# The end of a graph attention stage: scaling, residual and row statistics in whole passes in place of a loop over row blocks

## The chip, the core and the metric

The kernel runs on one core of a Trainium2 chip. The core has a matrix engine (TensorE, PE in the profile, with its weight loads as PEld), a vector engine (VectorE, DVE), an activation engine (ScalarE, ACT), GpSimd (POOL) and SyncE (SP), which issues transfers. Each engine runs its own list of instructions; they meet only at semaphores. The metric is the device time of one execution in microseconds, less is better.

## What is computed

Four layers act on `x`, 6250 nodes with 256 features, each on the layer-normed rows, each added back to `x`:

```python
x = x + _L0_gnn_ref(_layernorm(x), edge_index, W, a_l, a_r)       # graph attention, 4 heads of 64
x = x + _L0_ffn_ref(_layernorm(x)[None], W_ih, W_hh, ...)[0]      # LSTM over the 6250 rows, one after another
x = x + _L1_gnn_ref(_layernorm(x), edge_weight, weight, bias, edge_index, 2)   # weighted sum over edges
x = x + _L1_ffn_ref(_layernorm(x)[None], gamma, beta, Wr, ...)[0] # 8 experts, two of them for each row
```

The part that matters here is the end of the first layer and the norm that the second begins with:

```python
ex = jnp.exp(e - m[row])
denom = jax.ops.segment_sum(ex, row, num_segments=N)
out = jax.ops.segment_sum((ex / denom[row])[:, :, None] * h[col], row, num_segments=N)
x = x + out.reshape(N, H * F)
m = jnp.mean(x, axis=-1, keepdims=True); v = jnp.var(x, axis=-1, keepdims=True)
y = (x - m) / jnp.sqrt(v + 1e-05)
```

## The kernel before

Rows are held 128 at a time, one to a partition; the 6250 rows make NB = 49 such row blocks. `X` holds all of `x` on chip as 128 x 49 x 256 float32. `B` is a large shared buffer; in the attention its view `acc` (128 x 49 x 260) collects, for each row, 256 sums of weighted neighbours (4 heads of 64) and 4 sums of weights.

The program is a row of stages, each a block in which every engine has its own code. A block ends with a barrier: no engine starts the next stage before all have come to the end of this one. The order within an engine is the order in which the code is written, and waits on semaphores are written out by hand. The stages are: sorting of the edges, the table of transformed rows, the maxima of attention, the weighted sums of attention, the recurrence (one step for each of 6250 rows, in a loop of 24 turns of 256 steps and a remainder), the sums behind it, the second graph layer with its gathers, and the experts.

The change is at the end of the attention's stage, on VectorE alone. After the last sum is added to `acc` (line 670), VectorE turns the four weight sums of all rows into factors `den` (lines 718 and 719). Then a loop runs over the 49 row blocks (line 720), with five VectorE instructions in each turn:

- line 723 multiplies the block's 256 sums by the factors, one factor for 64 columns;
- line 724 adds the result to `X`;
- line 124, in the helper `row_stats`, takes the statistics of the block's rows (BN_STATS, 6 numbers for a row);
- line 126 turns them into mean and variance in `mv1` (BN_AGGR);
- line 128 copies these two numbers to the block's place in `MV`.

The block's number is in a register, so addresses and semaphore values are computed by register instructions in front of them. `do` and the helper `stand` put a wait behind nearly each instruction: the next one starts once the last one's result is written. After the loop, line 728 adds the epsilon to the 49 variances of each partition, and the stage's barrier follows. The recurrence's stage begins with the loads of its weights (lines 815 to 818, SyncE), the square root of the variances (line 824, ScalarE), the first block's norm on GpSimd (lines 871 to 875) and the scaling of the weights on VectorE (lines 976 to 993).

The instructions of the recurrence (lines 899 to 913 on TensorE, 1003 to 1018 on VectorE) are not touched. In each step TensorE, VectorE and ScalarE wait for one another in a ring. The loop over its 256-step turns is at line 789 (`all_blocks`).

Of the kernel before, what the change touches and what calls it, by code (L numbers as in the profile page):

```python
# [21 lines left out]
ALU = mybir.AluOpType  # L22
# [3 lines left out]
P = 128  # L26
N = 6250
D = 256
KD = D // P
NB = -(-N // P)  # L30
# [5 lines left out]
NHEAD, FH = 4, 64  # L36
# [41 lines left out]
def build(nc, x, src, dst, ew, W, a_l, a_r, W_ih, W_hh, b_ih, b_hh, W_lin, b_lin, fw, bw,  # L78
          Wg, bg, gamma, beta, Wr, br, W1, b1, W2, b2, out):
    top = ExitStack()  # L80
    with top:
        def sb(name, shape, dt=F32, ctx=top):
            return ctx.enter_context(nc.sbuf_tensor(name, shape, dt))

        def sem(name):
            return top.enter_context(nc.semaphore(name))

        v, s, g, m = nc.vector, nc.scalar, nc.gpsimd, nc.tensor.matmul
# [9 lines left out]
        X = sb("X", [P, NB, D])  # L98
        B = sb("B", [P, NB * MW])
        acc = B[:, :].rearrange("p (b w) -> p b w", w=MW)  # L100
# [7 lines left out]
        MV = sb("MV", [P, NB, 2])  # L108
# [7 lines left out]
        def stand(e, semaphore, value):  # L116


            e.wait_ge(semaphore, value)
            e.sem_inc(stood[e.engine], 1)  # L120

        def row_stats(e, c, b):

            c.up(v.bn_stats(stat6[:, 0, :], X[:, bass.ds(b, 1), :].rearrange("p b d -> p (b d)")))
            stand(e, c.sem, c.now)
            c.up(v.bn_aggr(mv1[:, :], stat6[:, 0, :]))
            e.wait_ge(c.sem, c.now)
            c.up(v.tensor_copy(MV[:, bass.ds(b, 1), :].rearrange("p b d -> p (b d)"), mv1[:, :]))
            e.wait_ge(c.sem, c.now)
# [6 lines left out]
        def blk(t, b):  # L136
            return t[:, bass.ds(b, 1), :].rearrange("p b d -> p (b d)")


        st = ExitStack()  # L140
        with st:
# [42 lines left out]
            with nc.Block() as block:  # L184
                @block.sync
                def _(e):
                    full = (NB - 1) * P
                    e.wait_ge(s1_set, 1)
                    e.dma_start(src_i[0:P - 1, :], src[0:(P - 1) * EC].rearrange("(p j) -> p j", j=EC)).then_inc(s1_ld[0], 16)
                    e.dma_start(src_i[P - 1:P, 0:ELAST], src[(P - 1) * EC:E].rearrange("(p j) -> p j", p=1)).then_inc(s1_ld[0], 16)  # L190
                    for f, o, a in ((1, dst_i, dst), (2, ew_f, ew)):
                        e.dma_start(o[0:P - 1, :], a[0:(P - 1) * EC].rearrange("(p j) -> p j", j=EC)).then_inc(s1_ld[f], 16)
                        e.dma_start(o[P - 1:P, 0:ELAST], a[(P - 1) * EC:E].rearrange("(p j) -> p j", p=1)).then_inc(s1_ld[f], 16)
                    e.dma_start(X[:, 0:NB - 1, :], x[0:full, :].rearrange("(b p) d -> p b d", p=P)).then_inc(s1_x, 16)
                    e.dma_start(X[0:LAST, NB - 1, :], x[full:N, :]).then_inc(s1_x, 16)
                    e.wait_ge(s1_pad, 2)
                    e.dma_start(sorted_d.rearrange("(p t) f -> p (t f)", p=P), pad_rec[:, :, :].rearrange("p t f -> p (t f)")).then_inc(s1_padded, 16)

                    e.wait_ge(s1_x, 32)
                    e.wait_ge(s1_padded, 16)  # L200
# [114 lines left out]
        st = ExitStack()  # L315
# [121 lines left out]
        def registers(e, name):  # L437
            return [e.alloc_register(f"{name}_{j}") for j in range(G)]
# [6 lines left out]
        def lo(i, j):  # L445
            return SE[:, bass.ds(i * G + j, 1), 0].bitcast(F32)
# [19 lines left out]
        def early(i, n):  # L466
            return isinstance(i, int) and i < n

        def over(i, n):
            return isinstance(i, int) and i >= NG - n  # L470

        st = ExitStack()
# [87 lines left out]
        st = ExitStack()  # L560
        with st:
# [3 lines left out]
            hotT = [sb(f"hotT{q}", [P, G, P], ctx=st) for q in range(2)]  # L565
            z = [sb(f"z{q}", [P, G, NHEAD], ctx=st) for q in range(2)]
            den = sb("den", [P, NB, NHEAD], ctx=st)
            s4_hot = sem("s4_hot")
            s4_T = sem("s4_T")
            s4_hotT = sem("s4_hotT")  # L570
# [10 lines left out]
            with nc.Block() as block:  # L581
# [75 lines left out]
                @block.vector  # L657
                def _(e):
                    regs = registers(e, "sum_block")

                    def mark(i, q):
                        for j in range(G):
                            v.tensor_scalar(hot[q][:, j, :], iota_row[:, :], lo(i, j), None, ALU.is_equal).then_inc(s4_hot, 1)

                    def take(i, j, first, blocks):
                        e.wait_ge(s4_sum, i * G + j + 1)
                        if not (first and j == 0):
                            e.wait_ge(s4_acc, i * G + j)
                        b = blocks[j]
                        v.tensor_tensor(blk(acc, b), blk(acc, b), bS[j][:, 0:MW], ALU.add).then_inc(s4_acc, 1)  # L670

                    def score(i, q):
                        p = q % 2
                        look = bL[p][:, 0:G * 8].rearrange("p (g f) -> p g f", g=G)
                        arrived(e, 1, i, q)
                        e.wait_ge(s4_look, i + 1)
                        v.tensor_tensor(z[p][:, :, :], look[:, :, 0:NHEAD], rows[q][:, :, D:MW], ALU.add).then_inc(s4_z, 1)
                        e.wait_ge(s4_z, i * 4 + 1)
                        v.scalar_tensor_tensor(z[p][:, :, :], z[p][:, :, :], 0.2, z[p][:, :, :], ALU.mult, ALU.max).then_inc(s4_z, 1)
                        e.wait_ge(s4_z, i * 4 + 2)  # L680
                        v.tensor_tensor(z[p][:, :, :], z[p][:, :, :], look[:, :, NHEAD:2 * NHEAD], ALU.subtract).then_inc(s4_z, 1)
                        e.wait_ge(s4_z, i * 4 + 3)
                        v.tensor_scalar(z[p][:, :, :], z[p][:, :, :], 0.0, None, ALU.min).then_inc(s4_z, 1)

                    for i in range(AHEAD):
                        mark(i, i)
                    score(0, 0)

                    def body(i, q, first, last):
                        p = q % 2  # L690
                        if not first:
                            blocks = blocks_of(e, regs, i - 1)
                        e.wait_ge(s4_exp, i + 1)
                        hr, hm = (t[:, :, 0:D].rearrange("p g (h f) -> p g h f", h=NHEAD) for t in (rows[q], msg[p]))
                        for j in range(G - 1):
                            v.tensor_tensor(hm[:, j, :, :], hr[:, j, :, :],
                                            msg[p][:, j, D:MW].rearrange("p (h o) -> p h o", o=1).to_broadcast([P, NHEAD, FH]), ALU.mult).then_inc(s4_msg, 1)
                        if not first:
                            for j in range(G):
                                take(i - 1, j, early(i, 2), blocks)  # L700
                        if not last:
                            score(i + 1, (q + 1) % DEEP)
                        if not over(i, AHEAD):
                            mark(i + AHEAD, (q + AHEAD) % DEEP)
                        if last:
                            blocks = blocks_of(e, regs, i)
                            for j in range(G):
                                take(i, j, False, blocks)
                    groups(e, body)
                    e.wait_ge(s4_acc, NT)  # L710

                    c = Count(s4_end)

                    def do(ins):
                        c.up(ins)
                        e.wait_ge(c.sem, c.now)

                    do(v.tensor_scalar(den[:, :, :], acc[:, :, D:MW], 0.5, None, ALU.max))
                    do(v.reciprocal(den[:, :, :], den[:, :, :]))
                    with e.Fori(0, NB) as b:  # L720
                        c.enter(b, 5)
                        hb = blk(acc, b)[:, 0:D].rearrange("p (h f) -> p h f", h=NHEAD)
                        do(v.tensor_tensor(hb, hb, blk(den, b).rearrange("p (h o) -> p h o", o=1).to_broadcast([P, NHEAD, FH]), ALU.mult))
                        c.up(v.tensor_tensor(blk(X, b), blk(X, b), blk(acc, b)[:, 0:D], ALU.add))
                        stand(e, c.sem, c.now)
                        row_stats(e, c, b)
                    c.leave(NB)
                    v.tensor_scalar(rs_t[:, :], MV[:, :, 1], EPS, None, ALU.add)


# [4 lines left out]
        st = ExitStack()  # L735
# [287 lines left out]
        st = ExitStack()  # L1023
# [151 lines left out]
        st = ExitStack()  # L1175
# [92 lines left out]
        st = ExitStack()  # L1268
# [49 lines left out]
        st = ExitStack()  # L1318
        with st:
# [341 lines left out]
            with stB:  # L1661
                xe = [sb(f"xe{q}", [P, D], ctx=stB) for q in range(2)]
                xT = [sb(f"xT{q}", [P, KD, P], ctx=stB) for q in range(2)]
                hb = [sb(f"hb{q}", [P, HID], ctx=stB) for q in range(2)]
# [253 lines left out]
```

## Time and profile before

| | |
|---|---|
| median of 3 runs | 18385.97 us (18375.93 to 18386.25) |
| the profiled execution | 18372.57 us |
| its span, first to last instruction | 18370.6 us |
| TensorE, VectorE, ScalarE, GpSimd busy | 67%, 59%, 39%, 19% of the span |
| granted TensorE clock, mean over the span | 0.622 of full speed |

A page of the profile gives busy times as shares of the whole span, then the span in 40 slices of 459 us each, with the busy share and the granted TensorE clock in tenths, and the costliest groups of instructions. The other views are asked of the same trace: a timeline lists instructions in order of their start; a view by line groups them with their mean length; a view of waits names who waited for whom; a view of windows gives each engine's busy time within a stretch. Names are the program's tiles, and L723 is line 723 of the kernel before. A name with q behind the engine (PEldq) is that engine's own sequencer.

### The profile page before, as it was taken

Reading aid. Unit: us, or ns where it says so; the run is one execution under the profiler, and the core shown is the slowest. Engines: PE = TensorE matmul, PEld = TensorE weight load, DVE = VectorE, ACT = ScalarE, POOL = GpSimd, SP = SyncE. Lnnn points to the kernel's source line nnn. Section 1 sums busy time; section 2 is a strip of 40 time slices with the busy share of each in tenths; the row PEclk is TensorE's granted clock in tenths of the full one; section 3 lists DMA queues with packets and bytes.
Section 4 is the critical chain, followed back from the end, with each engine's and each line's share of the span. In section 5 each row is a group of like instructions: output and inputs, shape, how many; then the busy total and the mean of one; then the engine's idle time right before and its main releaser. Section 6 shows DMA issues by size and latency. Waiting matters only on the chain. (4 is left out here: it accounts for less than half of the span.)

```text
span 18370.6 us, 643253 instructions
## 1 busy us (share of the span) xinstructions
PE 12297.5 (67%) x239756; PEld 9656.6 (53%) x239809; DVE 10787.4 (59%) x66506; ACT 7132.3 (39%) x37521; POOL 3468.5 (19%) x3746
## 2 busy tenths in 40 slices
PE   0207988767777777777777777777777777635566
PEld 0103345456666666666666666666666666523344
DVE  7406878755555555555555555555555555654453
ACT  0008953234444444444444444444444444310011
POOL 1777777500000000000000000000000000027722
PEclk9999988855555555555555555555555555567778
DMA  0000023300000000000000000000000000013322
GB/s 22 16 2 5 2 58 102 82 7 3 3 3 3 3 3 3 3 3 3 3 3 3 3 3 3 3 3 3 3 3 3 3 3 3 2 47 105 101 75 83
DMA packets 217640, 361.68 MB, mean 20 GB/s; under 512 B 94508, under 2 KB 151808, under 8 KB 214018
## 3 DMA queue, kind: packets, MB, share of 16 engines
q0 software_dynamic: 141456, 251.78, 5.5%
q1 hardware_dynamic: 58066, 57.37, 1.0%
q8 instruction: 1862, 30.51, 0.7%
q10 hardware_dynamic: 15264, 13.90, 0.2%
q14 instruction: 992, 8.13, 0.2%
HBM read 272.13 MB, written 50.67 MB: 18 GB/s over the span
## 5 line engine op out<-in xcount | busy, mean ns | idle before, releaser
L899 PE MATMUL bank<-h_parts,w_lo 128*128 128x1 f16 x100000 | 4536.5, 166 | 1666.7 <-DVE h_parts L1015 1666.7
L1003 DVE TENSOR_REDUCE gate_in<-bank 128x2 f32<-128x10 f32 x25000 | 3381.4, 166 | 2719.3 <-PE bank L905 2719.3
L899 PEld LDWEIGHTS bank<-h_parts,w_lo 128*128 128x128 f16 x100000 | 3644.6, 105 | 2242.6 <-DVE h_parts L1015 2208.4
L905 PE MATMUL bank<-h_parts,w_hi 128*128 128x2 f16 x100000 | 4204.2, 166 | 0.0
L831 ACT ACTIVATE sig_f<-gate_in 128x2 f32<-128x2 f32 x6250 | 1272.3, 204 | 6096.3 <-DVE gate_in L1003 6096.3
L905 PEld LDWEIGHTS bank<-h_parts,w_hi 128*128 128x128 f16 x100000 | 3633.3, 104 | 0.0
L913 PE MATMUL bank<-xp,ident_b 128*128 128x6 bf16 x25000 | 1744.9, 178 | 1651.7 <-DVE gate_in L1003 1468.9
L913 PEld LDWEIGHTS bank<-xp,ident_b 128*128 128x128 bf16 x25000 | 1245.7, 109 | 2312.2 <-DVE gate_in L1003 2139.5
L879 POOL COPY B<-h_rows 128x256 f32 (+1 forms) x49 | 19.4, 396 | 12093.5 <-DVE h_rows L1016 12093.5
L1015 DVE TENSOR_TENSOR h_parts<-sig_o,tan_c 128x2 f16<-128x2 f32 x6250 | 1025.3, 164 | 1682.0 <-ACT tan_c L839 1682.0
L837 ACT ACTIVATE sig_o<-gate_in 128x2 f32<-128x2 f32 x6250 | 1269.8, 203 | 571.2
L514 PE MATMUL bank<-diag,ones 128*128 128x512 f32 x1664 | 873.3, 606 | 691.2 <-ACT diag L500 690.0
L839 ACT ACTIVATE tan_c<-scan_out 128x2 f32<-128x2 f32 x6250 | 1272.0, 204 | 8.8 <-DVE scan_out L1012 8.8
L833 ACT ACTIVATE scan_add<-gate_in 128x2 f32<-128x2 f32 x6250 | 1259.5, 202 | 0.0
L835 ACT ACTIVATE scan_by<-gate_in 128x2 f32<-128x2 f32 x6250 | 1253.2, 201 | 0.0
L500 ACT ACTIVATE diag<-ident,ar_e 128x128 f32<-128x128 f32 x3328 | 992.8, 387 | 636.4 <-DMA ar_e<-ar_table,SE 630.2
L1008 DVE TENSOR_TENSOR scan_add<-sig_f,scan_out 128x2 f32<-128x2 f32 x6250 | 1008.5, 161 | 353.0
L1018 DVE TENSOR_TENSOR h_parts<-h_rows,h_parts 128x2 f16<-128x2 f32 x6250 | 1025.0, 164 | 215.6
L1012 DVE TENSOR_TENSOR_SCAN scan_out<-scan_by,scan_add 128x4 f32<-128x4 f32 x6250 | 1040.1, 166 | 10.6 <-ACT scan_by L835 10.6
L1016 DVE TENSOR_TENSOR h_rows<-sig_o,tan_c 128x2 f32<-128x2 f32 x6250 | 955.1, 153 | 0.0
L1289 PE MATMUL bank<-fe,hot 128*128 128x256 f32 x1664 | 605.8, 527 | 502.5 <-DMA fe<-feat_table,SE 344.6
L456 POOL DMA_INDIRECT fe<-feat_table,SE x832 | 787.8, 947 | 676.2 <-ACTq L1276 423.0
(313 smaller groups left out, 14283.6 us busy)
## 6 DMA issues: line engine op xcount, KB each, us to landing
xe<-dispatched SPq DMA_DIRECT2D x106, 128.0 KB, 2.0
expert_out<-yb ACTq DMA_DIRECT2D x106, 128.0 KB, 1.9
ar_e<-ar_table,SE POOLq DMA_INDIRECT x832
rows<-gat_table,SE POOLq DMA_INDIRECT x832
fe<-feat_table,SE POOLq DMA_INDIRECT x832
sorted_edges<-B POOLq DMA_INDIRECT x782, 2.1
gat_table<-hrow SPq DMA_DIRECT2D x49, 130.0 KB, 1.9
feat_table<-B SPq DMA_DIRECT2D x1, 6272.0 KB, 19.7
```

The source lines that it names most:

```text
L831: s.activation(sig_f[:, :], gate_in[:, 0, :], ACT.Sigmoid, scale=1 / W_SCALE).then_inc(f_ready, 1)
L833: s.activation(scan_add[:, :, 0], gate_in[:, 1, :], ACT.Tanh, scale=1 / W_SCALE)
L835: s.activation(scan_by[:, :, 1], gate_in[:, 2, :], ACT.Sigmoid, scale=1 / W_SCALE).then_inc(scan_ready, 1)
L837: s.activation(sig_o[:, :], gate_in[:, 3, :], ACT.Sigmoid, scale=1 / W_SCALE)
L839: s.activation(tan_c[:, :], scan_out[:, :, 1], ACT.Tanh).then_inc(tanh_cell, 1)
L899: m(bG[n][:, h * SUMS:h * SUMS + 1], w_lo[:, k, n * KD + h, :], h_parts[:, k, 0:1], start=False, stop=False, skip_group_check=True)
L905: ins = m(bG[n][:, h * SUMS:h * SUMS + 2], w_hi[:, k, n * KD + h, :], h_parts[:, k, :], start=False, stop=k == KD - 1, skip_group_check=True)
L913: m(bG[n][:, 0:KD * SUMS].rearrange("p (h c) -> p c h", c=SUMS)[:, 2:SUMS, :], ident_b[:, :], xp[r][:, :, u, n * KD:(n + 1) * KD], start=T ...
L1003: v.tensor_reduce(gate_in[:, n, :], bG[n][:, 0:KD * SUMS].rearrange("p (h c) -> p h c", c=SUMS), AX.X, ALU.add).then_inc(summed[n], 1)
L1012: v.tensor_tensor_scan(flat(scan_out), flat(scan_by), flat(scan_add), 0.0, ALU.mult, ALU.add).then_inc(cell, 1)
L1015: v.tensor_tensor(h_parts[:, :, 0], sig_o[:, :], tan_c[:, :], ALU.mult).then_inc(h_first, 1)
L1018: v.tensor_tensor(h_parts[:, :, 1], hcol, h_parts[:, :, 0], ALU.subtract).then_inc(h_second, 1)
```

## The change

In place of the loop, VectorE runs two multiplications (line 723 of the changed kernel), each over half of the row blocks (24 and 25), then two additions over the same halves (line 726), then 49 instructions for the statistics (line 737), each with its own place in a new tile `stats` (128 x 49 x 6), and 49 for mean and variance (line 740), which write into `MV` directly. The copies of line 128 are no longer there in this stage. The addresses are constants, so the registers go too. A half's addition waits for the same half's multiplication; the first of the statistics waits for both additions, the first of line 740 for all the statistics, and line 742 (formerly 728) for all of line 740. `row_stats` stays as it is for its other callers.

```diff
--- before.py
+++ after.py
@@ -565,6 +565,7 @@
             hotT = [sb(f"hotT{q}", [P, G, P], ctx=st) for q in range(2)]
             z = [sb(f"z{q}", [P, G, NHEAD], ctx=st) for q in range(2)]
             den = sb("den", [P, NB, NHEAD], ctx=st)
+            stats = sb("stats", [P, NB, 6], ctx=st)
             s4_hot = sem("s4_hot")
             s4_T = sem("s4_T")
             s4_hotT = sem("s4_hotT")
@@ -717,14 +718,27 @@
 
                     do(v.tensor_scalar(den[:, :, :], acc[:, :, D:MW], 0.5, None, ALU.max))
                     do(v.reciprocal(den[:, :, :], den[:, :, :]))
-                    with e.Fori(0, NB) as b:
-                        c.enter(b, 5)
-                        hb = blk(acc, b)[:, 0:D].rearrange("p (h f) -> p h f", h=NHEAD)
-                        do(v.tensor_tensor(hb, hb, blk(den, b).rearrange("p (h o) -> p h o", o=1).to_broadcast([P, NHEAD, FH]), ALU.mult))
-                        c.up(v.tensor_tensor(blk(X, b), blk(X, b), blk(acc, b)[:, 0:D], ALU.add))
-                        stand(e, c.sem, c.now)
-                        row_stats(e, c, b)
-                    c.leave(NB)
+                    def scaled(b0, b1):
+                        hb = acc[:, b0:b1, 0:D].rearrange("p b (h f) -> p b h f", h=NHEAD)
+                        return v.tensor_tensor(hb, hb, den[:, b0:b1, :].rearrange("p b (h o) -> p b h o", o=1).to_broadcast([P, b1 - b0, NHEAD, FH]), ALU.mult)
+
+                    def added(b0, b1):
+                        return v.tensor_tensor(X[:, b0:b1, :], X[:, b0:b1, :], acc[:, b0:b1, 0:D], ALU.add)
+
+                    half = NB // 2
+                    c.up(scaled(0, half))
+                    c.up(scaled(half, NB))
+                    e.wait_ge(c.sem, c.now - 1)
+                    c.up(added(0, half))
+                    e.wait_ge(c.sem, c.now - 1)
+                    c.up(added(half, NB))
+                    e.wait_ge(c.sem, c.now)
+                    for b in range(NB):
+                        c.up(v.bn_stats(stats[:, b, :], X[:, b, :]))
+                    e.wait_ge(c.sem, c.now)
+                    for b in range(NB):
+                        c.up(v.bn_aggr(MV[:, b, :], stats[:, b, :]))
+                    e.wait_ge(c.sem, c.now)
                     v.tensor_scalar(rs_t[:, :], MV[:, :, 1], EPS, None, ALU.add)
```

The list of VectorE's instructions shows the loop's turn before. `B` is the tile of `acc`, ISA and REGISTER_ALU set registers, and the name in brackets is the semaphore that an instruction waits for:

```order
L723 TENSOR_TENSOR B<-B,den 128x256
L716 ISA
L724 ISA [waits s4_end]
L724 TENSOR_TENSOR X<-X,B 128x256
L119 REGISTER_ALU
L124 BN_STATS stat<-X 128x6 [waits s4_end]
L119 REGISTER_ALU
L126 BN_AGGR mv<-stat 128x2 [waits s4_end]
L127 REGISTER_ALU
L128 ISA [waits s4_end]
L128 COPY MV<-mv 128x2
```

These rows run 49 times, with a wait in front of four of the five. In their place stand the following rows, which run once (`den`'s reciprocal is line 720 now):

```order
L720 RECIPROCAL den<-den 128x196 [waits s4_end]
L723 TENSOR_TENSOR B<-B,den 128x24x256 [waits s4_end]
L723 TENSOR_TENSOR B<-B,den 128x25x256
L726 TENSOR_TENSOR X<-X,B 128x6144 [waits s4_end]
L726 TENSOR_TENSOR X<-X,B 128x6400 [waits s4_end]
L737 BN_STATS stats<-X 128x6 [waits s4_end]
L737 BN_STATS stats<-X 128x6 x48
L740 BN_AGGR MV<-stats 128x2 [waits s4_end]
L740 BN_AGGR MV<-stats 128x2 x48
L742 TENSOR_SCALAR rs_t<-MV 128x49 [waits s4_end]
```

The five instructions of a turn became six rows of work, of which two stand for 48 equal ones, and six waits are left over all 49 blocks. What follows on VectorE at the end of the stage was, from the loop's branch to the start of the next stage:

```order
L720 COMPARE_AND_BRANCH
L728 TENSOR_SCALAR rs_t<-MV 128x49
L581 UNCONDITIONAL_BRANCH
L968 UNCONDITIONAL_BRANCH [waits barrier_Pool_Activation_PE_DVE_SP_release]
L976 RECIPROCAL rs_t<-rs_t 128x49
L977 CAST ident_b<-ident 128x128
```

and is now, behind line 742:

```order
L582 UNCONDITIONAL_BRANCH
L982 UNCONDITIONAL_BRANCH [waits barrier_Pool_Activation_PE_DVE_SP_release]
L990 RECIPROCAL rs_t<-rs_t 128x49
L991 CAST ident_b<-ident 128x128
L992 TENSOR_SCALAR minus_b<-ident 128x128
```

Only the branch of the loop is gone. The barrier (the release that the branch of line 968, now 982, waits for) and what VectorE does behind it stand in the order that they had; on the other engines no instruction moved.

## Rows read from the trace of the kernel before

**Rows 1.** Of the page, part 1: busy us (share of the span) x instructions.

```profile
PE 12297.5 (67%) x239756; PEld 9656.6 (53%) x239809; DVE 10787.4 (59%) x66506; ACT 7132.3 (39%) x37521; POOL 3468.5 (19%) x3746
```

**Rows 2.** The windows view: the tail, the preparation, a stretch of the recurrence.

```profile
core 0: us, PE busy (x) PEld busy (x) DVE busy (x) ACT busy (x) POOL busy (x), PEclk, DMA share, GB/s
3605.00:3739.00 134.00, 0.00 (x0) 0.00 (x0) 79.94 (x246) 0.00 (x0) 0.00 (x0) 0.50 0.00 0
3739.00:3784.00 45.00, 20.11 (x73) 13.04 (x74) 8.99 (x17) 20.88 (x28) 7.33 (x8) 0.50 0.12 47
5000.00:6000.00 1000.00, 728.40 (x18732) 626.22 (x18732) 593.19 (x4619) 452.33 (x2665) 8.95 (x20) 0.50 0.01 3
```

**Rows 3.** The timeline, end of the attention: start us, length us, engine, line.

```profile
3602.98 0.36 DVE L718 TENSOR_SCALAR den<-B 128x196 f32<-128x196 f32 x1
3603.37 1.38 DVE L719 RECIPROCAL den<-den 128x196 f32<-128x196 f32 x1
3605.08 0.42 DVE L723 TENSOR_TENSOR B<-B,den  x1 [0.33 <-DVE den L719]
3605.64 0.42 DVE L724 TENSOR_TENSOR X<-X,B  x1
3606.22 0.43 DVE L124 BATCH_NORM_STATS2 stat<-X 128x6 f32 x1 [0.16 <-DVE X L724]
3606.79 0.18 DVE L126 BATCH_NORM_AGGREGATE mv<-stat 128x2 f32<-128x6 f32 x1
3607.11 0.17 DVE L128 COPY MV<-mv 128x2 f32 x1
3607.82 0.43 DVE L723 TENSOR_TENSOR B<-B,den  x1 [0.54 <-DVE MV L128]
```

**Rows 4.** The timeline, after the loop.

```profile
3738.72 0.19 DVE L728 TENSOR_SCALAR rs_t<-MV 128x49 f32<-128x49 f32 x1 [0.21 <-DVE MV L128]
3739.18 0.34 SPq L815 DMA_DIRECT2D whf<-in_L_ffn_W_hh  x1
...
3746.64 1.21 DVE L981 TENSOR_TENSOR bias_row<-bias_row,bias 1x1024 f32<-1x1024 f32 x1 [6.62 <-DMA bias<-in_L_ffn_b_hh]
```

**Rows 5.** The waits view, 3605 to 3740 us: total us, times, longest us.

```profile
ACT L824 <- PEq L581: 141.3, 1, 141.3
DVE B L723 <- DVE MV L128: 25.2, 48, 0.5
```

**Rows 6.** The view by line and shape, VectorE, whole span.

```profile
L1254 DVE TENSOR_TENSOR B<-B,mean_b 128x12544 f32<-128x12544 f32 x1 | 13.2, 13224 | 0.0
L724 DVE TENSOR_TENSOR X<-X,B x49 | 20.8, 424 | 7.0
L310 DVE TENSOR_TENSOR B<-lane_f,hot 128x782 f32<-128x782 f32 x1 | 1.6, 1559 | 0.0
L696 DVE TENSOR_TENSOR msg<-rows,msg 128x256 f32<-128x256 f32 x624 | 228.0, 420 | 57.3 <-issue 49.3 <-ACT msg L596 2.3
L124 DVE BATCH_NORM_STATS2 stat<-X 128x6 f32 x195 | 83.3, 427 | 42.3 <-DVE MV L128 20.2 <-PEq L184 0.7 <-DVE X L724 0.2
L126 DVE BATCH_NORM_AGGREGATE mv<-stat 128x2 f32<-128x6 f32 x196 | 35.6, 182 | 28.8 <-DVE stat L124 7.6
```

**Rows 7.** The timeline, three VectorE instructions with no wait between them.

```profile
3589.40 1.10 DVE L696 TENSOR_TENSOR msg<-rows,msg 128x256 f32<-128x256 f32 x3 [0.39 <-ACT msg L596]
```

**Rows 8.** The view of line 789, branches: ns min/median/max, first to last start.

```profile
L789 PEldq COMPARE_BRANCH  x24: 83/3558/4037, 4278.1 to 15758.5; - x24
...
L789 DVEq COMPARE_BRANCH  x24: 55/63/63, 4279.6 to 15760.1; - x24
```

**Rows 9.** The timeline, one turn of the loop of line 789.

```profile
4281.93 0.18 PEld L913 LDWEIGHTS bank<-xp,ident_b 128*128 128x128 bf16 x4 [3.44 <-issue]
...
4282.77 0.32 DVE L1003 TENSOR_REDUCE gate_in<-bank 128x2 f32<-128x10 f32 x3 [3.07 <-PE bank L905]
...
4284.60 0.17 PE L913 MATMUL bank<-xp,ident_b 128*128 128x6 bf16 x1 [0.85 <-issue]
```

## The prediction

> **What bounds the kernel now.** I read the page first, then the windows, the timeline around the changed lines, and the waits. On the page no engine is busy for more than 67% of the span [rows 1]: the stages have different limits, so a change counts by its own stage. The windows show that stage's tail alone. From 3605 to 3739 us TensorE, ScalarE and GpSimd do nothing, no transfer moves, and VectorE works for 79.94 of 134 us in 246 instructions [rows 2]. The timeline says what they are: 49 turns of five instructions, and line 728 [rows 3, 4]. The waits view says who stands behind them: ScalarE waits 141.3 us for the end of the stage, and VectorE itself 25.2 us for its own copies of line 128 [rows 5]. Right after line 728 the barrier opens, and SyncE issues the next stage's first load at 3739.18 [rows 4]. So the tail is wholly on the path that sets the end: what it loses, the kernel loses. Nothing is late in its place, because all other engines are already standing at the barrier.
>
> **The old loop.** It is measured from the end of line 719 (3603.37 + 1.38 = 3604.75) to the start of line 728 (3738.72): 133.97 us. Its second turn begins 2.74 us after the first (3605.08 to 3607.82) [rows 3], and 49 × 2.73 = 133.8. The five instructions of a turn last 0.42 + 0.42 + 0.43 + 0.18 + 0.17 = 1.62 us; the other 1.1 us are waits, registers and the branch.
>
> **The two multiplications and two additions.** What one instruction over many blocks costs is shown by line 1254: the same kind of operation, float32, over the same 49 × 256 columns of the same buffer, with a repeated second operand, 13224 ns for 12544 columns. Line 724 takes 424 ns for 256 [rows 6]. The slope is (13224 − 424) / 12288 = 1.042 ns a column, the fixed part 424 − 267 = 157 ns. A half of 24 blocks is 6144 columns, 6.56 us; one of 25 is 6400, 6.82 us; both passes, 26.76 us. Each addition waits for its own half's multiplication, and the other half runs in between, so no wait stands empty. In the old loop line 724 alone was busy for 20.8 us.
>
> The overlap comes off that. Three instructions of line 696 without a wait between them take 1.10 us [rows 7], though each lasts 0.42: the next starts (1.10 − 0.42) / 2 = 0.34 us after the last, 0.08 before that one's end. Three such joints give 0.24: 26.52 us. The far bound is line 310, 1559 ns for 782 columns, whose output is written with gaps, 2.0 ns a column [rows 6]: 25088 columns would be 50.0 us. I take line 1254, as it has the same layout (256 columns in a row, then a step).
>
> **The statistics.** 49 instructions stand in a row without a wait between them. The trace has no such row of BN_STATS; line 124 lasts 427 ns [rows 6]. With line 696's overlap one starts each 0.347 us: 48 × 0.347 + 0.43 = 17.1 us. Below stands the slope alone, 49 × 0.267 = 13.1; above, the old loop's distance from line 124 to line 126 (3606.22 to 3606.79, 0.57): 27.9.
>
> **Mean and variance.** Again 49 in a row; line 126 lasts 182 ns. With 0.08 off, 48 × 0.10 + 0.18 = 5.0 us. Below stands the distance of three short reductions of 166 ns whose inputs were ready, (0.32 − 0.166) / 2 = 0.077 [rows 9]: 3.8 us; above, the loop's distance from line 126 to line 128 (0.32): 15.7. The 49 copies of line 128 go without a successor.
>
> **The waits that are left.** Six. A wait for a constant value behind a plain instruction is shown by line 719: it starts at 3603.37, line 718 ends at 3602.98 + 0.36 = 3603.34 [rows 3]. So 0.03 each; four stand empty (behind the reciprocal, the additions, the statistics and line 740), 0.1 us. Above stands the worst of the loop, 0.54 each with registers: 3.2. Queued behind each waiting instruction is only VectorE's own list, and the engines at the barrier.
>
> **The sum.** 26.52 + 17.1 + 5.0 + 0.1 = 48.7 us in place of 133.97: 85.2 us less. The profiled execution of 18372.57 us (span 18370.6 and 2 us around it) would become 18287.4. The median shown is 13.4 us above that execution; the tail does not change with it, so I take the difference off the median: 18385.97 − 85.2 = **18300.8 us**. All low ends together are 43.6 us (90.4 less), all high ends 50.0 + 27.9 + 15.7 + 3.2 = 96.8 (37.2 less).
>
> **Behind the barrier** I expect no difference. The preparation waits 6.62 us for a transfer that is issued after the barrier in either case [rows 4], and the recurrence ran at half the clock (0.50, its lower level of 1.2 GHz) both in the preparation and in the middle of its run [rows 2]. The clock had already gone down over the idle tail; a shorter one leaves the level of a stretch that lasts 12 ms to that stretch.
>
> **Rivals.**
> *No overlap.* VectorE could take the full recorded length for each of the 98 statistics instructions: 49 × 0.427 = 20.9 and 49 × 0.182 = 8.9, with 26.76 and 0.1 it is 56.7 us, 77.3 less, **18308.7 us**. For it: the loop never let two run together, so no row shows these two operations overlapped. Against it: line 696, whose 624 instructions of 420 ns fill 228.0 us and not 262 [rows 6]. The Trainium skill, VectorE: DVE Perf Modes, section "The DRAIN you can't avoid", speaks for this rival: eight copies with a semaphore behind each took as long as eight with one behind the last. By that rule removed waits bring nothing of themselves, and only fewer instructions count; the rows of line 696 disagree with it in part.
>
> *Slow passes or unhidden waits.* If the long passes run at line 310's pace, or the statistics keep the loop's distances, the tail is 70 to 97 us. Taking the first alone: 50.0 + 17.1 + 5.0 + 0.1 = 72.2, 61.8 less, **18324.2 us**. For it: no row has 96 groups of 64 columns with a factor each in one instruction. Against: line 723 with its four factors takes what line 724 takes (0.42 each) [rows 3].
>
> *The recurrence pays, and the kernel gets slower.* The list of VectorE in front of the recurrence grows: a loop of some 16 instructions and register steps becomes 102 in a row, and all that follows lies further back. The loop of line 789 jumps back over a long body at each turn, and on TensorE that jump takes 3558 ns at the median, 55 to 63 on VectorE [rows 8]: TensorE's next weights come 3.44 us late, once more its product 0.85 us late, and VectorE waits 3.07 us for them [rows 9]. Whatever VectorE itself pays at the jump is hidden there. If its new place made its own instructions come later than TensorE's, once a turn for 3.56 us, that is 24 × 3.56 = 85.4 us and cancels the gain; twice a turn is 170.9 us, **18471.7 us**, slower by 0.47%. It decides from 85.2 / 24 = 3.55 us a turn. Against it: TensorE's list has not moved and VectorE has a cover of 3 us at each turn. The Trainium skill, Runtime: NRT & Kernel Launch, section "Instruction fetch mechanics", says that a taken branch whose target is not at hand costs a fetch before execution goes on; the branch row of TensorE agrees with that, and no row here shows VectorE's share.
>
> *The change does nothing*, because another engine opens the barrier late: **18386 us**. TensorE, ScalarE and GpSimd have zero busy time in the tail [rows 2], so hardly.
>
> **How the numbers follow.** The forecast (80 to 91 us less) has 0.70, no overlap 0.14, slow passes or waits 0.08, the recurrence 0.06 (a third of it beyond the point from which it is slower than before by 0.2%, half between that and a gain of 0.2%), nothing 0.02. 0.2% is 37 us, about what a measurement of this kernel can tell from no change; the three runs lie within 10 us. The first three cases stay above 37 us even at their far ends. So faster 0.93, the same 0.05, slower 0.02. The range goes from the lowest run less the largest gain (18375.93 − 90.4 = 18285.5) to the middle of the slow-pass case (50 us less, 18336).
>
> **What the changed profile would show.** Two rows of line 723 of 6.5 to 6.9 us and two of line 726 alike, with no idle time between them; line 737 x49 filling some 17 us and line 740 some 5; line 742 starting 49 us after the reciprocal's end; the same 45 us of preparation; 24 turns of the recurrence with an unchanged branch on TensorE. I am wrong if line 737's instructions start 0.43 us or more apart, if a pass takes over 7 us, or if the distance from the barrier to the recurrence's last step grows by more than a few microseconds.

## The result, and the profile after

The changed kernel takes 18296.88 us at the median of 5 runs (18289.99 to 18299.57), against 18385.97 of the kernel before (5 runs, 18375.93 to 18388.66): 89.1 us or 0.48% less, ratio 0.9952 with the 95% interval [0.9938, 0.9967], which stays below 1: a small gain, clear of the scatter. 85.2 us less was forecast, 18300.8. The profiled execution takes 18289.99 us, its span 18288.1.

The timeline of the changed kernel (start us, length us, engine, line) from the reciprocal of `den` to the first load behind the barrier answers to [rows 3] and [rows 4]:

```profile
3605.58 1.38 DVE L720 RECIPROCAL den<-den 128x196 f32<-128x196 f32 x1
3606.99 13.29 DVE L723 TENSOR_TENSOR B<-B,den 128x6144 f32<-128x6144 f32 x2
3620.20 13.29 DVE L726 TENSOR_TENSOR X<-X,B 128x6144 f32<-128x6144 f32 x2
3633.53 16.11 DVE L737 BATCH_NORM_STATS2 stats<-X 128x6 f32<-128x256 f32 x49
3649.66 3.33 DVE L740 BATCH_NORM_AGGREGATE MV<-stats 128x2 f32<-128x6 f32 x49
3653.03 0.19 DVE L742 TENSOR_SCALAR rs_t<-MV 128x49 f32<-128x49 f32 x1
3653.49 0.34 SPq L829 DMA_DIRECT2D whf<-in_L_ffn_W_hh  x1
```

The two multiplications run from 3606.99, the two additions follow at 3620.20, before the last multiplication ends (3606.99 + 13.29 = 3620.28); 49 statistics take 16.11 us, 49 rows of line 740 3.33. The tail, from the reciprocal's end (3605.58 + 1.38 = 3606.96) to line 742 at 3653.03, is 46.1 us. It was 134.0. The forecast was 48.7. Six of the kernels below contain this tail unchanged; there it takes 46.07 to 46.08 us, so one execution is enough to read a tail.

The view by line and shape, VectorE alone, gives the single instructions (busy us, mean ns of one), to be held against [rows 6]:

```profile
L737 DVE BATCH_NORM_STATS2 stats<-X 128x6 f32<-128x256 f32 x49 | 16.1, 409 | 0.0
L723 DVE TENSOR_TENSOR B<-B,den 128x6400 f32<-128x6400 f32 x1 | 6.8, 6819 | 0.0
L723 DVE TENSOR_TENSOR B<-B,den 128x6144 f32<-128x6144 f32 x1 | 6.6, 6557 | 0.0
L740 DVE BATCH_NORM_AGGREGATE MV<-stats 128x2 f32<-128x6 f32 x49 | 3.3, 149 | 0.0
```

6819 and 6557 ns for a multiplication are what the slope of line 1254 gave (6.82 and 6.56). The statistics last 409 ns each and start each (16.11 − 0.41) / 48 = 0.327 us; line 740's last 149 ns and start each (3.33 − 0.15) / 48 = 0.066 us.

The waits view, 3600 to 3660 us, shows what the barrier's other side gained; ScalarE stood there for 141.3 us in [rows 5]:

```profile
ACT L838 <- PEq L582: 53.4, 1, 53.4
```

The windows view answers to [rows 2]: the tail, the preparation and the whole recurrence of the changed kernel.

```profile
core 0: us, PE busy (x) PEld busy (x) DVE busy (x) ACT busy (x) POOL busy (x), PEclk, DMA share, GB/s
3607.00:3653.00 46.00, 0.00 (x0) 0.00 (x0) 45.93 (x102) 0.00 (x0) 0.00 (x0) 0.51 0.00 0
3653.10:3698.00 44.90, 19.93 (x67) 12.86 (x67) 9.11 (x18) 20.86 (x28) 7.33 (x8) 0.50 0.12 47
3698.00:15880.00 12182.00, 8849.68 (x228150) 7604.85 (x228151) 7240.02 (x56241) 5502.16 (x32445) 105.49 (x236) 0.50 0.01 3
```

Still nothing but VectorE works in the tail, the preparation takes the same 45 us at a granted clock of 0.50, and the recurrence runs at 0.50 from end to end. Its length is read from the first and the last sigmoid of the forget gate, by the view of one line (x count: ns min/median/max, first and last start). In the kernel before:

```profile
L831 ACT ACTIVATE sig_f<-gate_in x6250: 203/204/204, 3784.7 to 15963.8; 128x2 f32<-128x2 f32 x196
```

and in the changed kernel:

```profile
L845 ACT ACTIVATE sig_f<-gate_in x6250: 203/203/205, 3698.9 to 15880.4; 128x2 f32<-128x2 f32 x196
```

15963.8 − 3784.7 = 12179.1 us before, 15880.4 − 3698.9 = 12181.5 now. So the two profiled executions, 82.6 us apart, add up: the tail gives 87.9; the sums of the attention end 2.2 us later in this execution (3606.96 for 3604.75), the recurrence takes 2.4 us more, and what follows its last step 0.9 more.

### The profile page after: what moved, and what is told of

It reads as the page before. It is cut to its first block and busy times, and to the rows that moved or that the text cites. A ratio compares the mean times of both kernels' runs of the same rounds, so it can differ in the third digit from the quotient of the medians.

```text
span 18288.1 us, 642472 instructions
## 1 busy us (share of the span) xinstructions
PE 12284.7 (67%) x239756; PEld 9645.2 (53%) x239809; DVE 10767.2 (59%) x66363; ACT 7130.1 (39%) x37521; POOL 3468.4 (19%) x3746
```

## The experiments

In each, the tail is the time from the reciprocal's end to the addition of epsilon, and the recurrence the time between the two sigmoids just shown. Unless a median is given, a kernel ran once, and its trace is what counts; a total of one execution is good to some 10 us. The runs were made on several chips, and the median of the kernel before differs by up to 16 us between sets of runs (18369.79 to 18385.97); where the total matters, the kernel before was run on the same chip.

**Only registers and branch gone.** The 49 blocks are written out, with the five instructions of the old turn and a wait for a constant behind each; besides the registers and the branch, two semaphore increments a turn go with the helper `stand` (21 ns each, 2.1 us in all):

```diff
-with e.Fori(0, NB) as b:
-    ...
+for b in range(NB):
+    hb = acc[:, b, 0:D].rearrange("p (h f) -> p h f", h=NHEAD)
+    do(v.tensor_tensor(hb, hb, den[:, b, :]..., ALU.mult))
+    do(v.tensor_tensor(X[:, b, :], X[:, b, :], acc[:, b, 0:D], ALU.add))
+    do(v.bn_stats(stat6[:, 0, :], X[:, b, :]))
+    do(v.bn_aggr(mv1[:, :], stat6[:, 0, :]))
+    do(v.tensor_copy(MV[:, b, :], mv1[:, :]))
```

> The tail (end of the reciprocal of den to the addition of epsilon) was 134.0 us before and is 46.1 after. Here the 49 blocks are written out one after another with constant addresses; the five instructions of a turn, the copy too, and a wait behind each of them are those of before, so only registers, register-valued waits and the branch are gone. Theory (a wait for a constant costs about 0.03 us, the rest of the loop's idle time is registers and the branch): 49 x (1.63 + 5 x 0.03) = 87 us. Rival (the idle time is the wait for the result itself, as line 124 to 126 show 0.15): 49 x (1.63 + 5 x 0.15) = 117 us or more.

Measured: 88.3 us. The timeline of one turn in this kernel:

```profile
3604.68 0.42 DVE L723 TENSOR_TENSOR B<-B,den 128x256 f32<-128x256 f32 x1
3605.14 0.42 DVE L724 TENSOR_TENSOR X<-X,B 128x256 f32<-128x256 f32 x1
3605.60 0.43 DVE L725 BATCH_NORM_STATS2 stat<-X 128x6 f32<-128x256 f32 x1
3606.06 0.18 DVE L726 BATCH_NORM_AGGREGATE mv<-stat 128x2 f32<-128x6 f32 x1
3606.28 0.17 DVE L727 COPY MV<-mv 128x2 f32<-128x2 f32 x1
3606.48 0.42 DVE L723 TENSOR_TENSOR B<-B,den 128x256 f32<-128x256 f32 x1
```

A turn takes 1.80 us (3604.68 to 3606.48) where it took 2.74 in [rows 3], and between an instruction's end and the next one's start, which waits for it, there are 0.03 to 0.04 us. So of the loop's idle time the result itself was the least part; 45.7 us of the 134.0 were registers, waits for a value that is computed in a register, and the branch, with the 2.1 us of `stand` among them.

**Passes alone.** Lines 723 and 726 as changed, the statistics in a loop with `row_stats`:

```diff
-for b in range(NB):
-    c.up(v.bn_stats(stats[:, b, :], X[:, b, :]))
-...
+with e.Fori(0, NB) as b:
+    c.enter(b, 3)
+    row_stats(e, c, b)
+c.leave(NB)
```

> The two passes as in the changed kernel, the statistics in a loop over the blocks with row_stats, as before. Theory: the passes 26.6 us, the loop at the pace that the same three instructions have in the second stage (396.41 to 397.92, 1.51 us a turn) 74 us: tail of 100.6 us. If the passes are the main part of the gain, as a count of bytes and fixed costs alone would have it, the tail would be below 70.

Measured: 99.5 us. The view by line and shape, the tail alone (busy us, mean ns, then idle before them):

```profile
L124 DVE BATCH_NORM_STATS2 stat<-X 128x6 f32 x49 | 20.9, 427 | 20.5 <-DVE MV L128 20.2 <-DVE X L726 0.2
L126 DVE BATCH_NORM_AGGREGATE mv<-stat 128x2 f32<-128x6 f32 x49 | 8.9, 182 | 7.1 <-DVE stat L124 0.2
L128 DVE COPY MV<-mv 128x2 f32 x49 | 8.3, 170 | 7.0
```

Three short instructions in a loop still lose 20.5 + 7.1 + 7.0 us of idle time.

**Statistics alone.** The multiplication and the addition in a loop, the statistics written out:

```diff
-c.up(scaled(0, half))
-...
+with e.Fori(0, NB) as b:
+    c.enter(b, 2)
+    hb = blk(acc, b)[:, 0:D].rearrange("p (h f) -> p h f", h=NHEAD)
+    do(v.tensor_tensor(hb, hb, blk(den, b)..., ALU.mult))
+    c.up(v.tensor_tensor(blk(X, b), blk(X, b), blk(acc, b)[:, 0:D], ALU.add))
+    stand(e, c.sem, c.now)
+c.leave(NB)
```

> Lines 723 and 724 in a loop over the blocks as before, the statistics written out without waits as in the changed kernel. Theory: a turn of two instructions is 0.42 + 0.15 + 0.42 and the 0.5 at the branch, 1.5 us, 74 us, with 16.1 + 3.4 of the statistics 94 us. The gains of this kernel (40) and of the one with the passes alone (33) need not add up to the 88 of the whole change: the branch's 0.5 us a turn goes only when both are out of the loop, which leaves some 15 to 25 us between.

Measured: 98.6 us, 4 more than expected:

```profile
L724 DVE TENSOR_TENSOR B<-B,den x49 | 20.8, 425 | 30.2 <-DVE X L725 29.9 <-DVE den L720 0.3
L729 DVE BATCH_NORM_STATS2 stats<-X 128x6 f32<-128x256 f32 x49 | 16.1, 407 | 0.3 <-DVE X L725 0.3
```

The multiplication waits 30.2 us in all, 0.62 a turn, not the 0.5 that a turn of five has. The two halves of the change bring 34.5 and 35.3 us by themselves, 69.8, and 87.9 together: 18 us can be had only when the loop goes altogether. Each half keeps a loop, and the wait at the top of its turn is there in both (20.2 and 29.9 us).

**Waits put back.** A wait behind each instruction of lines 737 and 740:

```diff
-    c.up(v.bn_stats(stats[:, b, :], X[:, b, :]))
+    do(v.bn_stats(stats[:, b, :], X[:, b, :]))
...
-    c.up(v.bn_aggr(MV[:, b, :], stats[:, b, :]))
+    do(v.bn_aggr(MV[:, b, :], stats[:, b, :]))
```

> The changed kernel with a wait for a constant put behind each of the 49 + 49 statistics instructions. Theory (instructions without a wait overlap by 0.08 us, and a wait costs the overlap and 0.03 more): line 737 takes 49 x 0.46 = 22.5 us instead of 16.1, line 740 takes 49 x 0.21 = 10.4 instead of 3.3: tail of 59.5 us instead of 46.1. Rival (no next instruction starts before the last one's end, so a wait is free): no difference, 46 us within 1.

Measured: 60.0 us, 13.9 more than without these waits.

```profile
L737 DVE BATCH_NORM_STATS2 stats<-X 128x6 f32<-128x256 f32 x49 | 20.9, 427 | 1.7
L740 DVE BATCH_NORM_AGGREGATE MV<-stats 128x2 f32<-128x6 f32 x49 | 8.9, 182 | 1.8
```

427 ns and 182 ns, the lengths of [rows 6], with 1.7 and 1.8 us of gaps. Against 16.1 and 3.3 us, the 98 waits cost 4.8 and 5.6 us of overlap and 3.5 of gaps. So the rival *no overlap* falls: its full lengths come back only with the waits. The Trainium skill, VectorE: DVE Perf Modes, section "The DRAIN you can't avoid", has eight copies that take as long with a semaphore behind each as with one behind the last; these instructions disagree by 13.9 us.

Together these runs make a ladder: 134.0, less registers and branch 88.3, less the copies and with long passes 60.0, less the waits 46.1.

**Passes in blocks.** Each pass as 49 instructions of one block without waits, the rest as changed:

```diff
-c.up(scaled(0, half))
-c.up(scaled(half, NB))
-...
+for b in range(NB):
+    hb = acc[:, b, 0:D].rearrange("p (h f) -> p h f", h=NHEAD)
+    c.up(v.tensor_tensor(hb, hb, den[:, b, :]..., ALU.mult))
+e.wait_ge(c.sem, c.now)
+for b in range(NB):
+    c.up(v.tensor_tensor(X[:, b, :], X[:, b, :], acc[:, b, 0:D], ALU.add))
```

> The changed kernel with each pass cut into 49 instructions of one block without waits between them (one wait behind each pass). Theory (start to start 0.34 us as line 696 shows): 2 x (48 x 0.34 + 0.42) = 33.5 us for the passes instead of 26.6, tail of 53 us. Rival (each instruction takes its full 0.42): 41.6 us, tail of 61. Either way long instructions are the small part of the gain, and the loop's overhead the large one.

Measured: tail 52.7 us, as expected; by line and shape:

```profile
L726 DVE TENSOR_TENSOR X<-X,B 128x256 f32<-128x256 f32 x49 | 16.5, 416 | 0.0
L723 DVE TENSOR_TENSOR B<-B,den 128x256 f32<-128x256 f32 x49 | 16.5, 418 | 0.0
```

That is 6.6 us more than the changed kernel. But the kernel took 18327.64 us, only 42 less than the kernel before on that chip (18369.79): the recurrence, which this edit does not touch, took 15920.1 − 3701.9 = 12218.2 us, 37 more. Its timeline at one turn of the recurrent loop:

```profile
4199.17 0.18 PEld L919 LDWEIGHTS bank<-xp,ident_b 128*128 128x128 bf16 x4 [3.50 <-issue]
...
4200.05 0.25 PE L911 MATMUL bank<-h_parts,w_hi 128*128 128x2 f16 x4
4202.57 0.32 DVE L1009 TENSOR_REDUCE gate_in<-bank 128x2 f32<-128x10 f32 x3 [5.69 <-issue]
```

TensorE has its weights at 4199.17 and ends the step's products at 4200.30, yet VectorE's first reduction starts at 4202.57: 5.69 us of idle time that nothing releases ("issue"). In the changed kernel the same place reads:

```profile
4196.23 0.18 PEld L927 LDWEIGHTS bank<-xp,ident_b 128*128 128x128 bf16 x4 [3.54 <-issue]
...
4197.30 0.32 DVE L1017 TENSOR_REDUCE gate_in<-bank 128x2 f32<-128x10 f32 x3 [3.39 <-PE bank L919]
```

There VectorE waits for TensorE, 3.39 us, and goes on at once.

**The place of VectorE's list.** This is what the third rival of the prediction asked about. 96 memsets of one column of a scratch tile, in the recurrence's stage before the wait for its weights, move VectorE's later list without touching anything else:

```diff
 v.memset(ones_row[:, :], 1.0)
+for i in range(96):
+    v.memset(filler[:, i:i + 1], 0.0)
 e.wait_ge(l5_w, 64)
```

> The changed kernel with 96 memsets of one column of a scratch tile on VectorE ahead of the wait for the recurrence's weights, under which they are hidden; all of VectorE's later list lies 96 instructions further back, as the change itself moved it by some 86. Theory: the recurrence's time from its first to its last sigmoid of line 845 (12181.5 us in the changed kernel, 12179.1 before) stays within 5 us. Rival (the place of VectorE's list decides what its jump costs at each of the 24 turns): it moves by 24 times 0.5 us or more, 12 us and up.

Measured:

```profile
L846 ACT ACTIVATE sig_f<-gate_in x6250: 203/204/205, 3695.4 to 15866.2; 128x2 f32<-128x2 f32 x196
```

15866.2 − 3695.4 = 12170.8 us, 10.7 less: outside the 5 us of the theory, and short of the rival's 12. The kernel took 18274.23 us; its span, 18272.2, is 15.9 less than that of the changed kernel, and the other 5.2 lie ahead of the recurrence (3.5) and behind it (1.7). In the program as built, the loop's first instruction is VectorE's 796th (counted from 0) in the kernel before, the 878th in the changed one, the 972nd with the passes in blocks, the 974th here. So the run with blocks (+37) and this one (−11) differ by two places. In five other kernels of this section (the four edits ahead of the blocks, and the two further loops below) the recurrence took 12179.4 to 12182.2 us, so +37 is no scatter. The next three kernels ask whether the place alone does it.

With 94 memsets (`range(94)`), the 972nd place:

> The changed kernel with 94 memsets in place of 96 in the same spot, two instructions fewer. The recurrence's loop on VectorE then begins at the same place of VectorE's list as where the passes were cut into blocks (there the recurrence took 12218.2 us, 23 waits of VectorE for nothing but its own instructions, 130.9 us). Theory (the place alone decides): 12216 to 12220 us for the recurrence, VectorE's first reduction of each turn waits some 5.7 us on issue, the kernel 37 us above the changed one's 18290 to 18297. Rival (the cut passes, or their stage, did it): 12171 as with 96, or 12181.5 as in the changed kernel.

Measured: 15913.0 − 3696.1 = 12216.9 us, and 18324.58 us in all. The waits view of the recurrence:

```profile
DVE gate_in L1020 <- issue: 129.7, 23, 6.0
```

23 waits, one at each jump back, 129.7 us, of which about 3.3 a jump would have been spent waiting for TensorE anyway.

With 88 memsets (`range(88)`), the 966th place:

> As the last one with 88 memsets, six instructions further forward. How wide is the bad place? With a list that was 9 instructions further forward than the bad one (the edit of the second stage) the recurrence took 12184.5. If the loss sets in gradually with the distance, this one lies between, 12190 to 12210 us; if it is a step within the last few instructions, 12185 or 12218.

Measured: 12198.9 us, between the two; with the edit of the second stage, below, the loop begins at the 963rd place and the recurrence took 12184.5. The waits view and one turn's timeline:

```profile
DVE scan_out L1029 <- issue: 40.2, 23, 2.1
```

```profile
4194.50 0.32 DVE L1020 TENSOR_REDUCE gate_in<-bank 128x2 f32<-128x10 f32 x3 [3.05 <-PE bank L920]
...
4195.02 0.16 DVE L1020 TENSOR_REDUCE gate_in<-bank 128x2 f32<-128x10 f32 x1
...
4197.25 0.17 DVE L1029 TENSOR_TENSOR_SCAN scan_out<-scan_by,scan_add 128x4 f32<-128x4 f32 x1 [2.08 <-issue]
```

Here the first reductions of the turn run as soon as TensorE allows, and the same stall stands some six instructions later, at the scan, 2.08 us long. In the lists as built, the late instruction is the 975th in both runs, the first reduction there and the scan here; the reduction at 4195.02, the 973rd, is on time. So the stall belongs to a place in the list and not to an operation. Six places further forward the loop's first instructions are there in time and the ones behind them are not.

The kernel before, with 176 memsets in the same spot (`range(176)`), the 972nd place:

> The kernel before with 176 memsets in the same spot, which bring its loop to the same place of the list. Theory (the place alone decides, whatever stands ahead): the recurrence takes 12216 to 12220 us instead of 12179.1, the kernel some 37 us more than before, 18407 to 18423. Rival (it belongs to the changed kernel's code): no difference to before.

Measured: 18412.2 us against 18372.83 of the kernel before on that chip (median of 9), the recurrence 16001.3 − 3785.6 = 12215.7:

```profile
DVE gate_in L1006 <- issue: 128.3, 23, 5.8
```

So the place alone does it, in either kernel. Why is argued and not shown, as no view shows a fetch of instructions: at each of the 23 jumps back VectorE would need instructions that are not at hand; TensorE's own stall of some 3.4 us hides that, unless the loop begins a few instructions ahead of an edge that lies between the 972nd and the 974th. The Trainium skill, Runtime: NRT & Kernel Launch, section "Instruction fetch mechanics", describes blocks of instructions that are fetched in order, and a fetch at a jump to a place that is not held; the three runs agree with it. No run here shows how long a block is.

**The same edit where it is hidden.** In the second stage the statistics' loop (line 388) written out in the same way:

```diff
-with e.Fori(0, NB) as b:
-    c.enter(b, 3)
-    row_stats(e, c, b)
-c.leave(NB)
+for b in range(NB):
+    c.up(v.bn_stats(stats2[:, b, :], X[:, b, :]))
+e.wait_ge(c.sem, c.now)
+for b in range(NB):
+    c.up(v.bn_aggr(MV[:, b, :], stats2[:, b, :]))
+e.wait_ge(c.sem, c.now)
```

> The changed kernel with the same edit of the statistics in the second stage (line 388's loop, the first norm), where GpSimd's scattered stores go on alone until about 1470 us. Theory: VectorE's loop of 74 us shrinks to 20 there, everything on VectorE up to the table's last row is some 50 us earlier, the stage ends when GpSimd ends, and the whole kernel gains nothing (0 within 10 us). Rival (VectorE time saved anywhere is gained): 54 us less.

Measured: 18297.62 us, as the changed kernel. In the changed kernel VectorE stood at that stage's end for this long (waits view, 380 to 1480 us):

```profile
DVE big_id L521 <- PEq L338: 575.6, 1, 575.6
```

and with the edit:

```profile
DVE big_id L524 <- PEq L339: 630.4, 1, 630.4
```

54.8 us were saved on VectorE and spent waiting. On this chip the kernel before took 18369.79 us, 72.2 more, where the change alone gained 89.1 on the medians: nothing of the 54.8 us shows.

**The same edit where it is not.** The two other loops that use `row_stats` written out, the statistics of one block running while the next block's product is made, the aggregations in a row at the end (the first loop's edit; the second's is alike):

```diff
-    with e.Fori(0, NB - 1) as b:
-        ...
+for b in range(NB):
+    e.wait_ge(s6_T, b + 1)
+    v.tensor_tensor(xb, xb, pb[2][0:n, 0:D], ALU.add).then_inc(s6_x, 1)
+    if b:
+        e.wait_ge(s6_x, b)
+        c.up(v.bn_stats(stats6[:, b - 1, :], X[:, b - 1, :]))
```

> The changed kernel with the two other loops that call row_stats written out too (behind the recurrence, line 1165, and behind the second graph layer, line 1425): one block's statistics run while the next block's product is on its way, mean and variance in a row at the end. Before, their turns take 2.13 and 2.60 us, with VectorE's own idle time at the branch on the path. Theory: the ring of TensorE and ScalarE sets the pace, 1.54 us (first two turns of the former) and about 1.7 us: 49 x 0.59 + 49 x 0.9 less 2 x 4 us for the rows at the end, some 65 us less than the changed kernel, 18232 us (between 18220 and 18255). Rival (the rings keep the old pace as TensorE or ScalarE is the bound already): 0 to 10 us.

Measured: 18221.7 us at the median of 5 runs against 18369.79 before on that chip, ratio 0.9919 [0.9905, 0.9933]; 18232 was expected (18220 to 18255). The first of the two loops in the changed kernel (view of one line):

```profile
L1175 DVE TENSOR_TENSOR X<-X,bank x49: 420/420/422, 16070.3 to 16172.7; 128x256 f32 x48, 106x256 f32<-106x256 f32 x1
```

and in this one:

```profile
L1177 DVE TENSOR_TENSOR X<-X,bank x49: 420/422/422, 16067.1 to 16140.2; 128x256 f32<-128x256 f32 x48, 106x256 f32<-106x256 f32 x1
```

102.4 us became 73.1 from the first to the last addition, 1.52 a turn. The second loop went from 127.8 us (17374.9 to 17502.7) to 88.2, 1.84 a turn, a little more than the 1.7 expected:

```profile
L1445 DVE TENSOR_TENSOR t<-bank,bg_b x49: 424/425/426, 17344.6 to 17432.8; 128x256 f32<-128x256 f32 x49
```

A turn of the first, by the timeline, shows the ring that sets the pace now:

```profile
16080.13 0.69 PE L1108 MATMUL bank<-ident,cp 128*128 128x128 f32 x2 [0.84 <-ACT cp L1079]
16080.85 0.42 DVE L1177 TENSOR_TENSOR X<-X,bank 128x256 f32<-128x256 f32 x1 [0.77 <-PE bank L1108]
16080.95 0.65 ACT L1079 ACTIVATE cp<-B 128x256 f32 x1 [0.88 <-PE bank L1108]
16081.19 0.42 DVE L1180 BATCH_NORM_STATS2 stats<-X 128x6 f32<-128x256 f32 x1
16081.65 0.69 PE L1108 MATMUL bank<-ident,cp 128*128 128x128 f32 x2 [0.84 <-ACT cp L1079]
```

The statistics (16081.19) lie beside ScalarE's copy (16080.95), and the next transposes start (16081.65) when that copy is done.

**All of it, at the 974th place.** The last kernel with the 96 memsets added:

> The kernel with all three loops written out, plus 96 memsets in that spot. With all three the time was 18221.7 us (ratio 0.9919). Theory: the recurrence takes 12171 us instead of 12179.8, so some 9 us less, ratio 0.9914, not to be told from 0.9919 by the interval but by the trace. Rival (the 10 us less of the run with 96 were that one execution's): 12180 us, no gain.

Measured: 18219.41 us, ratio 0.9917 [0.9903, 0.993].

```profile
L846 ACT ACTIVATE sig_f<-gate_in x6250: 203/203/205, 3696.9 to 15877.3; 128x2 f32<-128x2 f32 x196
```

15877.3 − 3696.9 = 12180.4 us: the expectation fell. Counted over single steps (the distances from sigmoid to sigmoid), both runs at this place have 6.4 us less outside the jumps than the changed kernel, 6.3 of it at one and the same step of each turn; at the jumps, the one execution with 96 memsets lost 4.3 us less than the changed kernel's and this one 5.2 more. So at one place the jumps of two executions differ by 9.5 us.

## Why the prediction came out as it did

*What bounds the kernel.* Right: the tail was on the path, and all of the 87.9 us arrived behind the barrier; the edit in the second stage shows the other case.

*The passes.* 26.52 us in the sum; 3620.20 − 3606.99 + 13.29 = 26.50 measured. One instruction in another stage with the same layout was enough. The bound by line 310 was never near.

*The statistics.* Forecast 17.1, measured 16.11. The direction was right, the overlap too small: start to start 0.327 and not 0.347.

*Mean and variance.* The worst term: 5.0 in the sum, 3.33 measured, below even the low bound of 3.8. The step that failed carried the 0.08 us of overlap from a 420 ns instruction to one of 182 ns; it was 0.182 − 0.066 = 0.116. Its low bound came from three reductions, each with a wait of its own in front. Their inputs were there: in the run with the passes in blocks TensorE had been done for 2.27 us (4200.30 to 4202.57) and the three took the same 0.32. Whether their waits or the operation made them slower than line 740, 0.077 for 0.066, no run here shows.

*The waits.* 0.1 us for those that stand empty; the joints at 3633.53, 3649.66 and 3653.03 show 0.02 to 0.04 each. The ladder gives the reason: a wait for a constant is cheap by itself and costs what it keeps from overlapping.

*The rivals.* No overlap is refuted by the waits put back. The recurrence's rival was given 0.06, with the argument that VectorE has a cover of 3 us at each jump. That argument is wrong in general: at the 972nd place the cover is too short by some 2.4 us a jump (there are 23 jumps, not the 24 of the prediction). The step behind it gets back 0.8, since TensorE's second delay then passes beside it; 37 us are left in all. The forecast held here by luck: the change moved the loop from the 796th place to the 878th, and both are harmless. With 94 instructions more ahead of the loop the same edit gained only 48 us (18324.58 against 18372.83 before on that chip). It would not have become slower: the price found is 37 us, not 85.

*Behind the barrier.* No difference was expected; the recurrence took 2.4 us more in the profiled execution, within what its jumps vary by. TensorE's branch kept its length, 3601 ns at the median (line 803 of the changed kernel) for 3558 in [rows 8].

The tail came out 2.6 us shorter than forecast, nearly all of it from the statistics (1.0) and from mean and variance (1.7). The difference of the medians, 89.1, and that of the two profiled executions, 82.6, lie on either side of the tail's 87.9; what is left varies from execution to execution.

## What to carry to other kernels

A loop over blocks on VectorE with short instructions can lose much of its time to registers, waits for computed values and the branch, here 45.7 us of 134.0: write it out, or make one instruction of it, but only where the trace shows the engine alone on the path; where another engine works longer, 55 us of VectorE bring nothing. Instructions without a wait between them overlap, so batch the like ones and wait once (13.9 us here). After any edit that changes the length of an engine's list ahead of a long unrolled loop, look at the first instructions behind the loop's jump: idle time with the reason "issue" there can come from the list's place and not from what the edit computes.

## What the runs showed that was not expected

Two instructions more or less ahead of a loop of 24 turns were worth 36 to 47 us of 18300 in the changed kernel: 12216.9 and 12218.2 us for the recurrence at the 972nd place, 12198.9 at the 966th, 12170.8 and 12180.4 at the 974th. In the kernel before, the 972nd place cost 36.6 us against the 796th. And 49 aggregations of 6 numbers, 182 ns each when waited for, ran 0.066 us apart when not.
